# Who rounds the block scales of an FP4 feed-forward in a one-core transformer kernel: GpSimd, or ScalarE with one subtraction left on GpSimd

## The edit

GpSimd's function `scale_parts` is taken out. VectorE computes the scale once, by a multiply and maximum with constants (`tensor_scalar`), and takes the reciprocal of that; the factor that settles ties, which was in the constant `SIXTH_DOWN`, becomes the scalar of the scaling product, which turns from `tensor_tensor` into `scalar_tensor_tensor`. ScalarE rounds the scale to bf16 by a copy, in its stream at planned time +0.25 (pairs) or +0.5 (half tiles). GpSimd keeps the subtraction of the two, now at the head of its later piece. When the weights are quantised, one VectorE operation on their scales goes away; so does the tile FLOOR.

```diff
-SIXTH_DOWN = float(np.float32(1 / 6)) * (1.0 + 2.0 ** -22)
+TIES_DOWN = 1.0 - 2.0 ** -23
@@ ff_times
-            ev += [(pair[p], "pair", p), (pair[p] + 0.2, "pairscale", p), (pair[p] + 0.9, "pairpool", p),
+            ev += [(pair[p], "pair", p), (pair[p] + 0.25, "pairscale", p), (pair[p] + 0.9, "pairpool", p),
-               (at[k] + 0.65, "hscale", k), (at[k] + 0.85, "hpool", k),
+               (at[k] + 0.5, "hscale", k), (at[k] + 0.85, "hpool", k),
@@ GpSimd
-            def scale_parts(bm, top, done, before_it):
-                po.tensor_scalar(bm[:, 1, :], bm[:, 0, :], SIXTH, X_UP * 1e-12, ALU.mult, ALU.max).then_inc(done, 1)
-                po.tensor_scalar(top, bm[:, 0, :], SIXTH, X_UP * 1e-12, ALU.mult, ALU.max).then_inc(done, 1)
-                pool.wait_ge(done, before_it + 2)
-                po.tensor_tensor(bm[:, 3, :], bm[:, 1, :], top, ALU.subtract).then_inc(done, 1)
...
-                    elif kind == "hscale":
-                        yield t0 + k * t
-                        pool.wait_ge(hmax_ready, i + 1)
-                        if i >= 2:
-                            pool.wait_ge(hq_parts, 2 * i - 2)
-                        scale_parts(BMH[:, i % 2, :, :], BMHT[:, i % 2, :], hscale_ready, 3 * i)
                     elif kind == "hpool":
                         yield t0 + k * t
+                        pool.wait_ge(htop_ready, i + 1)
+                        po.tensor_tensor(BMH[:, i % 2, 3, :], BMH[:, i % 2, 1, :], BMHT[:, i % 2, :],
+                                         ALU.subtract).then_inc(hrest_ready, 1)
                         pool.wait_ge(hq_ready, i + 1)
...
-                        pool.wait_ge(hscale_ready, 3 * i + 3)
+                        pool.wait_ge(hrest_ready, i + 1)
@@ ScalarE
+                    elif kind in ("pairscale", "hscale"):
+                        yield t0 + k * t
+                        scale, top, scale_ready, parts, top_ready = \
+                            (BMX, BMXT, xscale_ready, xq_parts, xtop_ready) if kind == "pairscale" else \
+                            (BMH, BMHT, hscale_ready, hq_parts, htop_ready)
+                        act.wait_ge(scale_ready, i + 1)
+                        if i >= 2:
+                            act.wait_ge(parts, 2 * i - 2)
+                        ac.activation(top[:, i % 2, :], scale[:, i % 2, 1, :], ACT.Copy).then_inc(top_ready, 1)
@@ VectorE, quantise
-                ve.tensor_reduce(bm[:, 0, :], blocks(src), AX.X, ALU.max,
-                                 apply_absolute_value=True).then_inc(max_ready, 1)
+                go(ve.tensor_reduce(bm[:, 0, :], blocks(src), AX.X, ALU.max, apply_absolute_value=True))
-                dve.wait_ge(max_ready, number)
-                go(ve.scalar_tensor_tensor(bm[:, 2, :], bm[:, 0, :], SIXTH_DOWN,
-                                           FLOOR[:, floor:floor + 1].broadcast_to([P, nb]), ALU.mult, ALU.max))
+                wait()
+                ve.tensor_scalar(bm[:, 1, :], bm[:, 0, :], SIXTH, floor, ALU.mult, ALU.max).then_inc(scale_ready, 1)
-                go(ve.reciprocal(bm[:, 2, :], bm[:, 2, :]))
+                dve.wait_ge(scale_ready, number)
+                go(ve.reciprocal(bm[:, 2, :], bm[:, 1, :]))
-                go(ve.tensor_tensor(blocks(t1), blocks(src), spread(bm[:, 2, :], nb), ALU.mult))
+                go(ve.scalar_tensor_tensor(blocks(t1), blocks(src), TIES_DOWN, spread(bm[:, 2, :], nb),
+                                           ALU.mult, ALU.mult))
@@ VectorE, weights
-                    step(ve.tensor_scalar(bm[:, 1, :], bm[:, 0, :], SIXTH, 1e-12, ALU.mult, ALU.max))
```

More of the change, by code:

```diff
@@ L230, in build @@
         BMHT = sb("BMHT", [P, 2, HH // BLK], BF16)
-        FLOOR = sb("FLOOR", [P, 2])
         YTS = XT2[:, 0, :].rearrange("p (b n) -> p b n", b=2)
@@ L308, in build @@
         pool_chain = psem("pool_chain")
-        w_max = psem("w_max")
+        w_scale = psem("w_scale")
         w_quant = psem("w_quant")
@@ L340, in build @@
         o_added = psem("o_added")
-        xmax_ready = psem("xmax_ready")
         xscale_ready = psem("xscale_ready")
+        xtop_ready = psem("xtop_ready")
+        xrest_ready = psem("xrest_ready")
         xq_ready = psem("xq_ready")
@@ L351, in build @@
         h_ready = psem("h_ready")
-        hmax_ready = psem("hmax_ready")
         hscale_ready = psem("hscale_ready")
+        htop_ready = psem("htop_ready")
+        hrest_ready = psem("hrest_ready")
         hq_ready = psem("hq_ready")
@@ L643, in prologue @@
                 ch.wait()
-                for m, floor in ((FLOOR[:, 0:1], 1e-12), (FLOOR[:, 1:2], X_UP * 1e-12)):
-                    ch.go(po.memset(m, floor))
-                ch.wait()
                 po.memset(NM2[:, :, :], 0.0).then_inc(consts, 1)
@@ L687, in project @@
                                      ALU.subtract).then_inc(rlo_ready, 1)
-            def scale_parts(bm, top, done, before_it):
-                po.tensor_scalar(bm[:, 1, :], bm[:, 0, :], SIXTH, X_UP * 1e-12, ALU.mult, ALU.max).then_inc(done, 1)
-                po.tensor_scalar(top, bm[:, 0, :], SIXTH, X_UP * 1e-12, ALU.mult, ALU.max).then_inc(done, 1)
-                pool.wait_ge(done, before_it + 2)
-                po.tensor_tensor(bm[:, 3, :], bm[:, 1, :], top, ALU.subtract).then_inc(done, 1)
             def ff(xb, tiles, first, alone, t0, k, before):
                 for t, kind, i in ff_times(tiles, first, alone)[0]:
-                    if kind == "pairscale":
+                    if kind == "pairpool":
                         yield t0 + k * t
-                        pool.wait_ge(xmax_ready, i + 1)
-                        if i >= 2:
-                            pool.wait_ge(xq_parts, 2 * i - 2)
-                        scale_parts(BMX[:, i % 2, :, :], BMXT[:, i % 2, :], xscale_ready, 3 * i)
-                    elif kind == "pairpool":
-                        yield t0 + k * t
+                        pool.wait_ge(xtop_ready, i + 1)
+                        po.tensor_tensor(BMX[:, i % 2, 3, :], BMX[:, i % 2, 1, :], BMXT[:, i % 2, :],
+                                         ALU.subtract).then_inc(xrest_ready, 1)
                         pool.wait_ge(xq_ready, i + 1)
@@ L710, in ff @@
                         pool.wait_ge(x_rounded, i + 1)
-                        pool.wait_ge(xscale_ready, 3 * i + 3)
+                        pool.wait_ge(xrest_ready, i + 1)
                         for j, scale in enumerate((BMXT[:, i % 2, :], BMX[:, i % 2, 3, :])):
@@ L1317, in moments, with quantise @@
                                         ALU.mult).then_inc(moments_ready, 1)
-            def quantise(src, t1, t2, bm, nb, floor, max_ready, number, done, t0, dt):
+            def quantise(src, t1, t2, bm, nb, floor, scale_ready, number, done, t0, dt):
                 go, wait = chain[0].go, chain[0].wait
                 yield t0
-                ve.tensor_reduce(bm[:, 0, :], blocks(src), AX.X, ALU.max,
-                                 apply_absolute_value=True).then_inc(max_ready, 1)
+                go(ve.tensor_reduce(bm[:, 0, :], blocks(src), AX.X, ALU.max, apply_absolute_value=True))
                 yield t0 + 0.16 * dt
-                dve.wait_ge(max_ready, number)
-                go(ve.scalar_tensor_tensor(bm[:, 2, :], bm[:, 0, :], SIXTH_DOWN,
-                                           FLOOR[:, floor:floor + 1].broadcast_to([P, nb]), ALU.mult, ALU.max))
+                wait()
+                ve.tensor_scalar(bm[:, 1, :], bm[:, 0, :], SIXTH, floor, ALU.mult, ALU.max).then_inc(scale_ready, 1)
                 yield t0 + 0.24 * dt
-                wait()
-                go(ve.reciprocal(bm[:, 2, :], bm[:, 2, :]))
+                dve.wait_ge(scale_ready, number)
+                go(ve.reciprocal(bm[:, 2, :], bm[:, 1, :]))
                 yield t0 + 0.34 * dt
                 wait()
-                go(ve.tensor_tensor(blocks(t1), blocks(src), spread(bm[:, 2, :], nb), ALU.mult))
+                go(ve.scalar_tensor_tensor(blocks(t1), blocks(src), TIES_DOWN, spread(bm[:, 2, :], nb),
+                                           ALU.mult, ALU.mult))
                 yield t0 + 0.54 * dt
@@ L1365, in weights @@
                     bm = BIG[:, 9856:9856 + 4 * nb].rearrange("p (a n) -> p a n", a=4)
-                    yield from quantise(src, t1, t2, bm, nb, 0, w_max, 1 if nb == 11 * C // BLK else 2, vec_chain,
+                    yield from quantise(src, t1, t2, bm, nb, 1e-12, w_scale, 1 if nb == 11 * C // BLK else 2, vec_chain,
                                         t0, 0.35 * WT_START)
@@ L1500, in ff_chains @@
                             dve.wait_ge(xq_parts, 2 * i - 2)
-                        yield from quantise(XNF[:, cols], Q1, Q2, BMX[:, i % 2, :, :], 32, 1, xmax_ready, i + 1, xq_ready,
+                        yield from quantise(XNF[:, cols], Q1, Q2, BMX[:, i % 2, :, :], 32, X_UP * 1e-12, xscale_ready, i + 1, xq_ready,
                                             t0 + k * t, 0.9 * k)
```

(2 more changed lines are left out.)

## The computation

```python
def fp4_quant_dequant(x):                      # blocks of 16 along the last dimension
    xb = x.reshape(shape[:-1] + (shape[-1] // BLOCK, BLOCK))
    scale = jnp.max(jnp.abs(xb), axis=-1, keepdims=True) / 6.0
    scale = jnp.maximum(scale, jnp.float32(1e-12))
    xn = xb / scale
    idx = jnp.searchsorted(_MID, jnp.abs(xn))
    q = _GRID[idx] * jnp.sign(xn) * scale
    return q.reshape(shape)
def fp4_linear(x, w):
    return jnp.einsum('bsk,nk->bsn', fp4_quant_dequant(x), fp4_quant_dequant(w))
gate = fp4_linear(x, w_gate); y = fp4_linear(x, w_up)      # 256 -> 704
return fp4_linear(_silu(gate) * y, w_down)                 # 704 -> 256

x = x + attn_a(_layernorm(x)); x = x + ffn(_layernorm(x))
x = x + attn_b(_layernorm(x)); x = x + ffn(_layernorm(x))
```

## Baseline

| what | value |
|---|---|
| time, median of 3 runs (lowest to highest) | 4488.04 us (4486.74 to 4490.07) |
| profiled execution: own time, span | 4500.98 us, 4499.1 us |
| granted TensorE clock, mean | 0.895 |
| busy: PE, DVE, POOL, ACT | 3524.9, 2765.2, 1747.9, 1547.2 us |
| chain that ended last: PE, DVE, POOL, issue, ACT, DMA | 37%, 25%, 14%, 11%, 6%, 4% |

### Its profile

The page is one execution under the profiler, slowest core; times in us unless marked ns, Lnnn a source line. Parts: engine busy times, 40 slices in busy tenths (PEclk is TensorE's granted clock), DMA queues, the critical chain, the costliest instruction groups (busy, mean ns, idle before and its releaser), DMA issues.

```text
span 4499.1 us, 58196 instructions
## 1 busy us (share of the span) xinstructions
PE 3524.9 (78%) x20618; PEld 1878.5 (42%) x20618; DVE 2765.2 (61%) x6542; ACT 1547.2 (34%) x3130; POOL 1747.9 (39%) x2542
## 2 busy tenths in 40 slices
PE   3668877888877887788877887778877788778876
PEld 2433434444444444344343443434444344434334
DVE  5735574865838657495656756476573865849437
ACT  1213333333333433233332333433333333324342
POOL 2521153541626335262443514444152532616216
PEclk8778988899988999899988998989988899989887
DMA  1012011121011210202102011112101121020210
GB/s 59 1 36 71 22 34 35 35 64 36 3 36 34 64 36 3 69 1 64 36 3 69 25 42 36 31 39 64 27 12 36 33 64 36 3 65 5 64 29 10
DMA packets 96906, 160.58 MB, mean 36 GB/s; under 512 B 13904, under 2 KB 33232, under 8 KB 95568
## 3 DMA queue, kind: packets, MB, share of 16 engines
q1 hardware_dynamic: 96592, 156.60, 13.9%
HBM read 81.05 MB, written 58.72 MB: 31 GB/s over the span
## 4 chain that ended last, share of the span: by engine, by line
PE 37%; DVE 25%; POOL 14%; issue 11%; ACT 6%; DMA 4%; SPq 1%; POOLq 0%; DVEq 0%; another core or an unknown queue 0%; ACTq 0%
DVE NM L1392 7%; PE PS L1098 5%; POOL HQ L732 4%; PE PS L964 3%; PE PS L789 3%; DMA BIG<-content_parts_d 3%; PE PS L855 2%; PE PS L824 2%; PE PS L1037 2%; PE PS L825 2%; POOL SC L726 2%; ACT XN L1164 2%; DVE ST L1307 2%; PE PS L1103 2%; PE PS L807 2%
## 5 line engine op out<-in xcount | busy, mean ns | idle before, releaser
L1152 ACT ACTIVATE BIG<-PS 128x512 f32<-128x512 f32 (+3 forms) x1536 | 701.1, 488 | 861.0 <-PE PS L825 857.9
L1392 DVE TENSOR_REDUCE NM<-PS 128x1 f32<-128x512 f32 (+3 forms) x1536 | 800.6, 546 | 122.3 <-PE PS L810 105.2
L807 PE MATMUL PS<-BIG 128*128 128x512 f16 (+3 forms) x1536 | 491.0, 352 | 309.1 <-DVE NM L1392 212.6
L824 PE MATMUL PS<-BIG 128*128 128x512 f16 (+3 forms) x1536 | 515.7, 343 | 109.8 <-ACT BIG L1152 50.1
L964 PE MATMUL PS<-WGU_hi,SC 128*128 128x352 f16 x2048 | 487.0, 329 | 63.7 <-DVE SC L1509 47.0
L658 POOL TENSOR_SCALAR_AFFINE_SELECT BIG<-BIG 128x512 f32<-128x512 f32 x256 | 183.0, 715 | 876.9 <-ACT BIG L1152 875.7
L825 PE MATMUL PS<-QX,KX 128*128 128x512 f16 (+3 forms) x1536 | 511.2, 340 | 0.0
L682 POOL TENSOR_TENSOR SC<-SC 128x512 f32<-128x512 f32 x128 | 162.1, 1267 | 833.7 <-DVE SC L1551 833.7
L807 PEld LDWEIGHTS PS<-BIG 128*128 128x128 f16 x1536 | 150.5, 100 | 587.6 <-DVE NM L1392 412.8
L726 POOL TENSOR_TENSOR SC<-SC 128x352 f16<-128x352 f32 x256 | 238.5, 932 | 336.2 <-DVE SC L1345 326.6
L789 PE MATMUL PS<-BIG,VB 128*32 128x512 f32 (+3 forms) x3072 | 351.5, 532 | 18.3 <-POOL BIG L658 17.4
(11 more groups left out here) (189 smaller groups left out, 6479.9 us busy)
## 6 DMA issues: line engine op xcount, KB each, us to landing
BIG<-rope_parts_d SPq DMA_DIRECT2D x192, 256.0 KB, 3.9
rope_parts_d<-SC SPq DMA_DIRECT2D x128, 256.0 KB, 2.4
BIG<-content_parts_d SPq DMA_DIRECT2D x128, 128.0 KB, 5.7
XU<-n_L_attn_a_hidden_states SPq DMA_DIRECT2D x8, 1024.0 KB, 5.8
content_parts_d<-SC SPq DMA_DIRECT2D x64, 128.0 KB, 2.5
XV<-XU SPq DMA_DIRECT2D x8, 1024.0 KB, 4.6
out_y<-XV SPq DMA_DIRECT2D x8, 1024.0 KB, 5.0
content_parts_d<-CLQ SPq DMA_DIRECT2D x32, 128.0 KB, 2.6
```

What stands on the lines that cost most here:

```text
L807: last = mm(o[:, 0:w], q[:, s, qt * P:(qt + 1) * P], kk[:, s, k0:k1], start=True, stop=not diagonal)
L824: mm(o[:, 0:q1 - q0], kk[:, s, kt * P:(kt + 1) * P], q[:, s, q0:q1], start=True, stop=False)
L1152: ac.activation(PT[:, n % 2, s, 0:q1 - q0], ring(u, kind)[:, 0:q1 - q0], ACT.Exp, scale=SCALE_B).then_inc(e_done, 1)
L1392: ve.tensor_reduce(out, o[:, 0:k1 - k0], AX.X, ALU.max, negate=True).then_inc(m_done, 1)
```

## A guess before measuring

In the feed-forward VectorE or TensorE was taken as the fuller engine. VectorE gets back some 39 us, half counted because TensorE sets about half of the stretches: 20 us, 0.45%, giving 4468 us, range 4432 to 4500.

## On the chip

The edit hardly moved the run time (+0.34%).

The changed kernel takes 4505.97 us (median of 10 runs, 4496.35 to 4517.39); the kernel before took 4489.06 us in the 10 runs beside it (4485.24 to 4502.73). The ratio is 1.0034, 95% interval 1.0024 to 1.0045: the kernel became slower by some 15 us, where a gain of 20 had been forecast. Executions of one kernel spread over some 20 us, and the granted TensorE clock with them (35 runs of the kernel before: 4482.83 us at a mean clock of 0.900, 4501.12 at 0.895); the profiled execution of the changed kernel is one of its shorter ones (4501.17 us) and that of the kernel before one of its longer ones (4500.98 us), so the two spans are the same by chance. What differs has to be found stretch by stretch, not in the span.

The account below looks back on a forecast made before the run.

Parts of the forecast that it names:

- VectorE sets the pace, GpSimd follows: Feed-forward stretches: VectorE or TensorE is fuller, GpSimd has room; little of the about 152 us taken off GpSimd is on the path.
- VectorE gets back some 39 us: VectorE's small scale operation in 256 half tiles and 64 pairs falls to 0.16 to 0.19 us; half counted, 20 us.
- ScalarE's wait, 4520 us: In-order ScalarE waits for VectorE's scale, delaying exponentials and tanh: 0.25 us on 128 half tiles, 32 us, nothing got back.
- the side that had a chance of 0.18: Whole kernel: the outcome slower by over 0.2%, chance 0.18.
- keeps its time: TensorE sets about half of the feed-forward's stretches and gains nothing there, so only half of VectorE's 39 us counts.

## Looking back

### Why the prediction was wrong

**The cause.** The changed kernel is slower by 0.34% (interval 0.24 to 0.45%) because in one place of each sequence GpSimd's one remaining small subtraction (scale minus its bf16 part), now released by ScalarE's copy, starts 0.03 us ahead of VectorE's scaling product. The product takes 0.58 instead of 0.52 us, TensorE's wait (the gap) behind it 0.65 instead of 0.61 us, and 2 to 3 us later, in most sequences, TensorE's granted clock falls to its lower level (1.2 GHz) once more than before. A sequence with this extra fall lasts 537.5 to 542.9 us, mostly about 539, instead of about 536. Shown by taking it away: with the subtraction of that one half tile in 32 put behind GpSimd's next operation, and all the rest of the change in place, the gap was 0.59 us, the fall was gone, and the kernel took 4494.5 us, ratio 1.0002 (0.9989 to 1.0015). Across eleven traces the extra fall is in 18 of the 21 sequences of the three kernels with the wider gap (0.64 to 0.69 us: the changed kernel, the same with memsets elsewhere, and the same with ScalarE's copy put behind the tanh), and in none of the 56 of the other eight (0.59 to 0.62 us). The size fits: the second to seventh of the eight sequences take together 3210.8 to 3221.5 us in the eight traces without the fall, 3224.2 in that of the changed kernel with three falls among them, and 3232.5 and 3239.1 in the two with six.

The step from the gap to the clock is not shown by itself. Three sequences had the wide gap and no fall; two tries to widen the gap in the kernel before left it at 0.61 to 0.62 us; and whether the length of the wait counts, or that the work behind the product comes some 0.05 us later, no run separates.

**"VectorE sets the pace, GpSimd follows": right.** The forecast expected little from GpSimd's shorter work itself. GpSimd's rounding subtractions of two half tiles follow each other at 4.30 us at best in both traces; of the 237 us taken from GpSimd, 163 came back as waiting for VectorE ahead of that subtraction (326.6 to 489.3 us). That part held.

**"VectorE gets back some 39 us": the step that failed.** The forecast saw that VectorE's small scale operation took 265 ns in the mean against 159 at best (436 for pairs), and laid the excess to GpSimd's small operations that start at the same moment; half of the 39 us was its whole gain of 20 us. After they were gone, the means were 269 and 425 ns: 95.9 us of these operations became 96.0, so the term measured nothing. The two engines do hinder each other, but the forecast had the wrong partner and the wrong moment. The removed operations were the main neighbour in only 65 of 256 half tiles of before, where VectorE took 0.17 to 0.21 us. The longest instances, 0.95 us, stood beside GpSimd's 512-column product, which the change leaves: VectorE's operation began while that product ran and ended 0.03 to 0.04 us after it. VectorE's busy time as a whole rose by 7 us.

The Trainium skill (GPSIMD Engine Reference, Key points) says that GpSimd shares its SBUF interfaces with VectorE, and that they contend when a VectorE instruction has two SBUF inputs or reads in its two-port mode. The trace agrees for the scaling product, which reads two tiles (0.52 us became 0.58). For the small operation, which in the changed kernel reads one tile and still takes up to 0.95 us, no run here shows which of the two it is.

**"ScalarE's wait, 4520 us": nearly the time, not the way.** The forecast's strongest way to a slower kernel was that ScalarE, waiting for VectorE's scale, holds back the exponentials and the tanh, for 32 us. ScalarE does stand idle for that scale, 300.0 us ahead of the copies of the half tiles. But with the copy put behind the tanh the kernel took 4513.6 us, 1.0043, no better. The measured 4506 us lies outside the range of 4432 to 4500, on the side that had a chance of 0.18. Phases with the clock's low stretches at the same places are as long as before within 0.2 us, so neither ScalarE's order nor the longer products cost anything directly; with the one subtraction moved, 59 products still took 0.58 us in the mean, and the loss was gone. That a forecast way to 4520 us lies near the measured time is luck.

**What the forecast did not have** was the clock as a term: it stood at nothing, without a reason. The forecast said that TensorE "keeps its time" in the stretches that it sets, and counted only time saved on other engines. In this kernel about 3 us of clock in each of up to 7 sequences, some 20 us, outweigh every direct effect that the change had. The Trainium skill (TensorE: Matmul & The Clock Gate, Part 1) says that the clock's ratio was one of two only in the kernels measured there, and that the number of slow matmuls at a kernel's start varies from run to run. The trace agrees on the first: every clock record of the eleven traces is 0.5 or 1.0. The variation is seen here within one execution of the changed kernel, where the same instructions lasted 536.5 and 539.0 us.

**Still open:** with the rounding back on GpSimd and the rest of the change kept, the kernel took 4500.0 us, 1.0017 (1.0005 to 1.0029), with no extra fall in its one trace. VectorE's two new operations alone, in the kernel before, were even (4490.85 us, 0.9997). That remainder of some 7 us has no cause shown; in the trace the excess lies ahead of the middle sequences (787.7 us, against 773.8 to 778.7 in seven other traces), and the trace of the kernel before is as long there (785.3).

### What to carry to other kernels

Before counting on relief for an engine, list what stands beside the slow instances of an instruction: here the mean of 265 ns mixed instances of 0.18 us with ones of 0.95 us, and the neighbour that was taken out stood beside the fast ones. Relief for an engine that already waits for another becomes more waiting, and it moves when its remaining operations start; ask what they now collide with. When a change of 0.3% has no home in the busy times, compare phases with equal granted clock first: if those agree, look for the place where the clock first differs, and at the engine's gaps just ahead of it.

### What the runs showed of the hardware

- A gap of TensorE longer by 0.04 us (0.61 to 0.65, with one of 0.67 us close behind it) went with one more fall of the granted clock in 18 of 21 sequences. With it the low stretches behind it moved: that phase and the three behind it changed in length by +1.0 to +1.5, +2.9, -2.8 and about +2 us.
- A VectorE operation on 22 columns took 0.18 us beside GpSimd's `tensor_scalar` on 22 columns and 0.95 us beside its 1.05 us product of 512 f16 columns. In all 43 cases in two traces in which it began while such a product ran, it ended 0.03 to 0.04 us after the product.
- Of two operations side by side, the one that began second took longer: VectorE's product took 0.58 us when GpSimd's small subtraction began 0.03 us ahead of it (and took 0.23), and 0.53 us when it began 0.11 us ahead of the subtraction (which then took 0.51).
- A memset of 64 columns ahead of VectorE's product cost no time: the product behind it showed 0.46 us instead of 0.52, and what came after began as before.
